# Moving the row-maximum products of an attention layer out from among the experts' first-layer products

## The chip, the cores and the metric

The program runs on one core of a Trainium2 chip. The metric is the device time of one execution in microseconds (us). The kernel before took 863.43 us (median of three runs, 860.52 to 863.92). Its engines are TensorE (PE in the profile, its weight loads PEld), VectorE (DVE), ScalarE (ACT), GpSimd (POOL) and SyncE (SP, which issues DMAs here).

## The reference, cut to what matters

One transformer layer on 4 x 1024 tokens of width 128: layer norm, causal attention with 16 heads of width 8, and beside it a mixture of 8 experts (128 to 512 to 128, exact gelu), of which each token takes two. The three parts are added.

```
xn = layernorm(x)
q, k, v = split(xn @ w_qkv); wei = softmax(mask(q @ k.T * 8**-0.5)); attn = (wei @ v) @ w_proj + b_proj
gates = top-2 softmax of xn @ Wg.T
h = gelu(xn @ W1[e] + b1[e]); o = h @ W2[e] + b2[e]; ffn = sum over e of gates[e] * o[e]
out = x + attn + ffn
```

The softmax subtracts each row's maximum before its exponential, so the kernel computes the scores twice: once with queries as rows, only for the maxima, and once with keys as rows, for the exponentials.

## The kernel before, in words

**Units.** Attention is cut into 16 units (4 batches x 4 groups of 4 heads). A unit has twelve steps (`SUB`, line 52), each a block of 128 keys by up to 512 queries. In a step TensorE makes the scores of 4 heads in two halves ("scores", line 766: two products into one of two pairs of PSUM banks), ScalarE takes the exponential (line 655), GpSimd zeroes what lies above the diagonal (line 568), and one step later TensorE multiplies by the values ("values", line 780, 8 products in the trace).

**Maxima.** For each unit there are 48 "max" parts (`MAXES` x 4 heads, line 58): one product of 32 rows (line 748) and its reduction on VectorE (lines 966, 970 and 971). They belong to the next unit: while unit n runs, the maxima of unit n+1 are made. After the first 16 and after the last of them, VectorE negates the maxima ("negate", line 909), and "rows" carries them into the operand of the next scores.

**Experts.** The tokens of the experts lie in 39 blocks of 256, spread over units 3 to 14: nine of these units have three blocks, three (6, 10 and 14) have four. Each unit opens with its blocks' first layer ("hidden", lines 702 to 704: 12 products of 256 columns into a pair of banks, the same two pairs that the scores use), and ScalarE takes gelu of them (line 667). Gelu after exponentials, and exponentials after gelu, each need a table load on ScalarE. The second layer ("down", line 838, 8 products in the trace) is spread over the steps, two per block; VectorE moves its result (line 1011), and "send" scatters it.

**PSUM.** Maxima, "down", "rows", "turn", "project", "columns", "qk" and "rows_in" all rotate through three banks (`aux`), in the order of the schedule. `aux_free` (line 691) makes TensorE wait, before each such part, until the part three places earlier has been moved out of its bank. TensorE runs its instructions in order, so all that stands behind such a wait stands too.

**Order.** One list, `SCHED` (line 240), gives the order on every engine. `unit_parts` (line 127) writes it: `todo` holds the maxima of the next unit, `take(count)` removes some of them, and what is left over is divided evenly over the steps by line 167. `row_phase` (line 116) places up to four maxima around the two halves of the scores, so that products of different 32-row strips lie side by side: a maximum, one half, two maxima, the other half, a maximum. Where no part of a step fills the whole array, "warm" (line 790) puts three products (6 in the trace) ahead of the next one.

In units 3 to 14 the list is: hidden, four or three maxima, hidden, the last values of the unit before, maxima, hidden, maxima; 12 of the 48 are gone by then, and each of the twelve steps takes three. Units 1 and 2 have no expert blocks; there each of the twelve steps takes four. Unit 15 has no maxima to make.

Of the kernel before, what the change touches and what calls it, by code (L numbers as in the profile page):

```python
# [69 lines left out]
def blocks_of(f):  # L70

    return range(FIRST[f], FIRST[f + 1])
# [43 lines left out]
def row_phase(n, s, maxima):  # L116


    low, high = [x for x in maxima if x[2] % HG < 2], [x for x in maxima if x[2] % HG >= 2]
    first = [(low, 1), (high, 0)] if len(low) >= len(high) else [(high, 0), (low, 1)]  # L120
    parts = []
    for beside, half in first:
        parts += beside[:1] + [("scores", n, s, half)] + beside[1:]
    return parts


def unit_parts(n):

    parts, f, nf = [], GROUP_OF.get(n), GROUP_OF.get(n + 1)
    ahead = [("max", n + 1, m) for m in range(NM)] if n + 1 < UNITS else []  # L130
    if n == 0:
        ahead = [("max", 0, m) for m in range(HALF_M, NM)] + ahead
    todo = list(ahead)

    def take(count):
        group, todo[:] = todo[:count], todo[count:]
        return group

    def after_maxima(group):

        out = []
        for x in group:
            if x[2] == HALF_M - 1 or x[2] == NM - 1:
                out.append(("negate", x[1], int(x[2] == NM - 1)))
        return out

    def late_values():
        if n > 0:
            parts.extend([("values", n - 1, NS - 1), ("evacuate", n - 1, 1)])

    if n >= 1 and n + 2 < UNITS:
        parts.append(("relay", n + 2))
    if f is not None:
        for b in blocks_of(f):
            parts.append(("hidden", f, b))
            if b - FIRST[f] == 1:
                late_values()
            group = take(12 // len(blocks_of(f)))
            parts.extend(group + after_maxima(group))
        if f + 1 < NGRP:  # L160
            parts.append(("load_up", f + 1))
    subs = [(b, u) for b in blocks_of(f) for u in range(BK // P)] if f is not None else []
    full_array = ("rows_in", "turn", "columns", "project", "qk", "down", "hidden")
    step_of = (2, 3, 4, 5, 7, 8) if len(subs) == 6 else range(2, 2 + len(subs))
    here = 0
    for s in range(NS):
        count = -(-len(todo) // (NS - s))
        if n == 0:
            count = 8 if s < 4 else 6
        group = take(count)  # L170
        if not any(x[0] in full_array for x in parts[here:]):
            parts.append(("warm", n, s))
        here = len(parts)
        parts.extend(row_phase(n, s, group[:4]))
        parts.extend(group[4:] + after_maxima(group))
        if s == 0 and f is None:
            late_values()
        if s > 0:
            parts.append(("values", n, s - 1))
        if s == 0 and n > 0:  # L180
            parts.append(("rows", n, 1))
        if s == 3 and n == 0:
            parts.append(("rows", 0, 1))
        if s == 7 and n + 1 < UNITS:
            parts.append(("rows", n + 1, 0))
        if s == 1 and n > 0:
            parts.append(("turn", n - 1, 1))
        if subs and s - 1 in step_of:
            parts.append(("send", f) + subs[step_of.index(s - 1)])
        if subs and s in step_of:  # L190
            parts.append(("down", f) + subs[step_of.index(s)])
        if s == 4:
            parts.append(("evacuate", n, 0))
        if s == 3 and n % G4 == 0 and n > 0:
            parts.append(("columns", n // G4 - 1, 1))
        if s == 6:
            parts.append(("turn", n, 0))
        if s in (5, 7) and (n == 6 or (n % G4 == 0 and n > G4)):
            parts.append(("project", 0 if n == 6 else n // G4 - 1, s // 2 - 2))
        if s in (2, 3, 4, 5) and n % G4 == 1 and n // G4 + 1 < B:  # L200
            parts.append(("qk", n // G4 + 1, s % 2, s // 2 - 1))
        if s == 8 and n % G4 == G4 - 1:
            parts.append(("columns", n // G4, 0))
        if s == 11 and n == UNITS - 1:
            parts.append(("project", B - 1, 0))
        if s == 9 and f is not None and f + 1 < NGRP:
            parts.append(("load_down", f + 1))
        if nf is not None and s == 7:
            parts.append(("load_rows", nf))
            if nf == 0:  # L210
                parts.extend([("reload",), ("load_up", 0), ("load_down", 0)])
        if nf is not None and s in (10, 11):
            parts.append(("rows_in", nf, s - 10))
        if n < 2:
            i = 4 + 30 * n + (5 * s + 1) // 2
            for x in range(i, 4 + 30 * n + (5 * s + 6) // 2):
                parts.append(("scatter", x, 0))
        if n == UNITS - 1 and s == 0:
            parts.extend(("fetch_back", b) for b in range(B))
        if n == UNITS - 1 and s in (4, 6, 8, 10):  # L220
            b = (4, 6, 8, 10).index(s)
            parts.append(("combine", b))
            if b < B - 1:
                parts.append(("store", b))
    return parts


def schedule():

    parts = setup_parts()  # L230
    for n in range(UNITS):
        parts += unit_parts(n)
    n = UNITS - 1
    parts += [("values", n, NS - 1), ("evacuate", n, 1), ("turn", n, 1),
              ("columns", B - 1, 1), ("project", B - 1, 1), ("store", B - 1)]
    scatters = iter([(t, k) for k in range(TOPK) for t in range(NT)])
    return [("scatter",) + next(scatters) if x[0] == "scatter" else x for x in parts]
# [829 lines left out]
```

How the kernel before makes its waits and increments, by code:

```python
def wait(eng, sem, value):  # L280
    if value > 0:
        eng.wait_ge(sem, value)
# [126 lines left out]
        @block.sync  # L410
        def _(sp):
            for b in range(B):
                sp.dma_start(xn[:, TPB * b:TPB * b + TPB, :], x_v[:, b]).then_inc(x_loaded[b], 16)
                if b == 0:
                    sp.dma_start(wall[:, 0:C], w_qkv[:, C:2 * C]).then_inc(w_loaded, 16)
                    sp.dma_start(wall[:, C:2 * C], w_qkv[:, 0:C]).then_inc(w_loaded, 16)
                    sp.dma_start(wall[:, 2 * C:3 * C], w_qkv[:, 2 * C:3 * C]).then_inc(w_loaded, 16)
            sp.dma_start(wp[:, :], w_proj).then_inc(p_loaded, 16)
            sp.dma_start(bp[:, :], b_proj.partition_broadcast(P)).then_inc(p_loaded, 16)
            sp.wait_ge(smallT_done, 1)
            sp.dma_start(b_scr[:, :, 0:CH].rearrange("e p c -> p e c"),
                         b1T.rearrange("p (e c) -> p e c", c=CH)).then_inc(b_stored, 16)
            sp.dma_start(b_scr[:, :, CH:CH + C], b2.unsqueeze(1).to_broadcast([E, P, C])).then_inc(b_stored, 16)
            experts = {}
            for part in SCHED:
                what = part[0]
                if what == "relay":
                    n = part[1]
                    i, rows = n % 3, slice(32 * (n % G4), 32 * (n % G4) + 32)
                    if n < 3:
                        sp.wait_ge(zeroed, 9)
                    else:
                        sp.wait_ge(sc_ready, both(PAIRI, n - 3, NS - 1))
                    if n % G4 == 0:
```

## Time and profile before

| | |
|---|---|
| median of three runs | 863.43 us (860.52 to 863.92) |
| the profiled execution | 866.94 us, span of its trace 865.2 us |
| busy share of the span | PE 85%, PEld 48%, DVE 64%, ACT 52%, POOL 33% |
| mean granted TensorE clock | 0.848 of 2.4 GHz |
| units 3 to 14 | 565.4 us in all, first at 260.2 us, last ends at 825.6 us |

All times below are us from the start of the span. A unit is read in two stretches: the front, from its first expert product to the scores of step 2, and the tail, from there to the first product of the next unit. A matmul's duration in the trace runs until its modelled end, so the distance from one start to the next is what a product costs in a row of them.

### The profile page before, as it was taken

The numbers are of one execution on the slowest core, as the hardware profiler recorded it, in microseconds if no ns is written. First come the engines' busy times: TensorE is split into PE (matmuls) and PEld (weight loads), VectorE is DVE, ScalarE is ACT, GpSimd is POOL, SyncE is SP. The second block draws the span as 40 slices with busy tenths as digits, with TensorE's granted clock in tenths as the row PEclk, the third lists the DMA queues.
The fourth block names the chain that finished last, engine by engine and source line by source line (L and its number), as shares of the span: only waits on it lengthen the run. The fifth ranks groups of instructions, "written<-read, shape, count | busy, mean of one in ns | idle before, by whom it ended". The sixth has DMA issues, their size and how long they took to land.

```text
span 865.2 us, 15136 instructions
## 1 busy us (share of the span) xinstructions
PE 739.7 (85%) x5021; PEld 419.3 (48%) x5021; DVE 556.7 (64%) x2164; ACT 449.4 (52%) x717; POOL 282.4 (33%) x454
## 2 busy tenths in 40 slices
PE   3683689988888989888998989879998989999995
PEld 2562344434435554544555555545554554546543
DVE  5649455555765677757667666756577667676656
ACT  2211232234455566646556665657566665666673
POOL 7102834565411333333232413222232323141421
PEclk9655555557996999999799989999699999897998
DMA  6998300211266150705234342506143433430064
GB/s 155 168 146 250 132 28 29 73 37 37 62 179 177 52 153 22 198 22 142 79 87 123 86 119 68 162 13 185 39 114 96 108 98 82 142 109 4 22 175 127
DMA packets 96261, 88.74 MB, mean 103 GB/s; under 512 B 8368, under 2 KB 83672, under 8 KB 96184
## 3 DMA queue, kind: packets, MB, share of 16 engines
q1 hardware_dynamic: 91432, 78.05, 35.4%
q0 software_dynamic: 4544, 9.35, 3.3%
q8 instruction: 40, 0.66, 0.3%
q10 hardware_dynamic: 208, 0.38, 0.2%
q14 instruction: 37, 0.30, 0.1%
HBM read 50.18 MB, written 21.32 MB: 83 GB/s over the span
## 4 chain that ended last, share of the span: by engine, by line
PE 65%; DVE 19%; SPq 4%; DMA 4%; ACT 3%; issue 3%; POOL 2%; ACTq 0%; DVEq 0%
PE ov L780 18%; PE aux L748 16%; PE aux L838 10%; PE aux L790 6%; DVE maxes L970 5%; SPq L449 3%; DVE junk L971 3%; PE sc L702 3%; DMA hid<-in_L_ffn_W 2%; PE aux L795 2%; DVE xrow L1024 2%; PE sc L703 2%; PE sc L704 2%; DVE maxes L966 2%; PE aux L818 1%
## 5 line engine op out<-in xcount | busy, mean ns | idle before, releaser
L655 ACT ACTIVATE probs<-sc 128x1024 f32<-128x1024 f32 (+3 forms) x384 | 295.3, 810 | 254.9 <-PE sc L766 253.3
L748 PE MATMUL aux<-kT,qT 32*128 32x512 f32 (+3 forms) x768 | 245.6, 484 | 64.7 <-DVE maxes L971 21.0
L568 POOL TENSOR_SCALAR_AFFINE_SELECT probs<-probs 128x256 f32<-128x256 f32 x256 | 103.8, 409 | 389.9 <-ACT probs L655 387.0
L966 DVE TENSOR_REDUCE maxes<-aux 128x1 f32<-128x512 f32 x256 | 163.4, 683 | 64.4 <-PE aux L748 61.1
L970 DVE TENSOR_REDUCE maxes<-aux 128x1 f32<-128x128 f32 (+2 forms) x384 | 161.1, 419 | 65.4 <-PE aux L748 64.4
L748 PEld LDWEIGHTS aux<-kT,qT 32*128 32x128 f32 x768 | 109.1, 205 | 178.3 <-DVE maxes L971 52.7
L780 PE MATMUL ov<-probs,v 128*32 128x512 f32 (+3 forms) x1536 | 188.9, 568 | 5.5 <-POOL probs L568 5.3
L766 PE MATMUL sc<-qT,kT 32*128 32x512 f32 (+3 forms) x768 | 170.0, 465 | 8.0 <-DMA qT<-mT 6.9
L971 DVE CUSTOM_DVE_ANT_0 junk<-aux,cst 128x128 f32<-128x128 f32 x512 | 140.3, 282 | 16.1 <-PE aux L748 15.1
L593 POOL DMA_INDIRECT ys<-ysb,back x78 | 75.9, 973 | 79.0 <-issue 45.7
L838 PEld LDWEIGHTS aux<-w2b,hid 128*128 128x128 f32 x624 | 80.3, 201 | 42.8 <-DVE maxes L971 30.4
L838 PE MATMUL aux<-w2b,hid 128*128 128x128 f32 x624 | 93.5, 295 | 0.0
L766 PEld LDWEIGHTS sc<-qT,kT 32*128 32x128 f32 x768 | 74.6, 202 | 12.2 <-DMA qT<-mT 6.8
L561 POOL DMA_INDIRECT xs<-xrow,posi x64 | 62.0, 968 | 39.5 <-ACT probs L655 25.8
L790 PEld LDWEIGHTS aux<-cst 128*128 128x128 f32 x342 | 56.2, 243 | 36.6 <-DVE maxes L971 15.2
L667 ACT ACTIVATE hid<-sc,bias 128x256 f32<-128x256 f32 x156 | 61.2, 475 | 24.4 <-PE sc L704 24.0
L1011 DVE TENSOR_TENSOR ysb<-aux,bias 128x128 f32<-128x128 f32 x78 | 22.7, 292 | 79.5 <-PE aux L838 78.1
L790 PE MATMUL aux<-cst 128*128 128x128 f32 x342 | 67.7, 348 | 4.3 <-DVE maxes L971 4.3
L780 PEld LDWEIGHTS ov<-probs,v 128*32 128x32 f32 x1536 | 31.9, 114 | 50.6 <-issue 36.4
L702 PE MATMUL sc<-xsh,w1b 128*128 128x256 f32 x156 | 48.8, 313 | 0.0
L703 PE MATMUL sc<-xsl,w1b 128*128 128x256 f32 x156 | 44.9, 288 | 0.0
L704 PE MATMUL sc<-xsh,w1b 128*128 128x256 f32 x156 | 44.8, 287 | 0.0
(117 smaller groups left out, 640.6 us busy)
## 6 DMA issues: line engine op xcount, KB each, us to landing
w1b<-w_scr SPq DMA_DIRECT2D x39, 512.0 KB, 4.3
w2b<-in_L_ffn_W SPq DMA_DIRECT2D x39, 256.0 KB, 3.6
xs<-ysb SPq DMA_DIRECT2D x6, 838.5 KB, 20.4
xrow<-in_L_attn_x SPq DMA_DIRECT2D x8, 512.0 KB, 6.6
kT<-kqh SPq DMA_DIRECT2D x32, 128.0 KB, 2.6
qT<-kqh SPq DMA_DIRECT2D x32, 128.0 KB, 2.6
w_scr<-w1b SPq DMA_DIRECT2D x8, 512.0 KB, 2.7
xsin<-xs SPq DMA_DIRECT2D x9, 387.0 KB, 3.8
```

Source lines behind the costliest of these rows:

```text
L568: nc.gpsimd.affine_select(out=block_, in_=block_, compare_op=ALU.is_ge, fill=0.0, base=0, pattern=[[0, 2], [1, P]], channel_multiplier=-1) ...
L593: nc.gpsimd.indirect_dma_start(out=ys[:, :], out_offset=bass.IndirectOffsetOnAxis(ap=back[:, f % 2, i:i + 1], axis=0), in_=ysb[:, i, :], i ...
L655: nc.scalar.activation(probs[:, s % 2, 2 * half:2 * half + 2, 0:cols], pair(part)[:, :, 0:cols], ACT.Exp).then_inc(sc_done, 1)
L702: nc.tensor.matmul(out_, wh_, mh, start=True, stop=False)
L748: nc.tensor.matmul(bank(part)[:, 0:cols], qT[n % 3][rows, P * i:P * i + P], kT[n % 3][rows, k0:k0 + cols], start=True, stop=True).then_inc ...
L766: last_ = nc.tensor.matmul(pair(part)[:, h % 2, 0:cols], kT[n % 3][rows, P * j:P * j + P], qT[n % 3][rows, q:q + cols], start=True, stop=True)
L780: last_ = nc.tensor.matmul(ov[32 * h:32 * h + 32, W - cols:W], v[:, at:at + 32], probs[:, s % 2, h, 0:cols], start=(j == 0), stop=(j == (3 ...
L790: nc.tensor.matmul(bank(unit)[:, 0:P], ident, upper, start=True, stop=True)
L838: last_ = nc.tensor.matmul(bank(part)[:, 0:C], hid[:, i, ch, P * u:P * u + P], w2b[i][:, ch, :], start=(ch == 0), stop=(ch == CH - 1))
L966: nc.vector.reduce_max(maxes[:, i, slot, h:h + 1], bank(part)[:, 0:cols], axis=AX.X).then_inc(aux_d, 1)
L970: nc.vector.reduce_max(maxes[:, i, other, h:h + 1], bank(part)[:, 0:cols - P], axis=AX.X)
L971: nc.vector.tensor_tensor_reduce(out=junk[:, AUXI[part] % 3, :], in0=bank(part)[:, cols - P:cols], in1=cmask, scale=1.0, scalar=LOW, op0=A ...
```

## The change

The two lines that put maxima after each "hidden" part are gone. All 48 maxima stay in `todo`, and line 167 gives each of the twelve steps four of them. `row_phase` now always sees two of the lower and two of the upper 32-row strips. The negation of the first 16 maxima moves from step 1 to step 3; that of the last stays in step 11. Units 0, 1, 2 and 15 are as before, and no product, reduction or DMA is added or dropped.

```diff
             parts.append(("hidden", f, b))
             if b - FIRST[f] == 1:
                 late_values()
-            group = take(12 // len(blocks_of(f)))
-            parts.extend(group + after_maxima(group))
         if f + 1 < NGRP:
             parts.append(("load_up", f + 1))
```

## Rows read from the trace of the kernel before

**Rows 1.** The page: busy time by engine, and the chain that ended last.
```profile
PE 739.7 (85%) x5021; PEld 419.3 (48%) x5021; DVE 556.7 (64%) x2164; ACT 449.4 (52%) x717; POOL 282.4 (33%) x454
PE 65%; DVE 19%; SPq 4%; DMA 4%; ACT 3%; issue 3%; POOL 2%; ACTq 0%; DVEq 0%
```

**Rows 2.** Busy time by stretch: unit 7's experts, its steps 0 and 1, its tail.
```profile
core 0: us, PE busy (x) PEld busy (x) DVE busy (x) ACT busy (x) POOL busy (x), PEclk, DMA share, GB/s
456.30:465.53 9.23, 7.68 (x61) 5.96 (x60) 5.76 (x36) 6.96 (x16) 0.39 (x2) 1.00 0.76 191
465.53:470.92 5.39, 4.92 (x34) 2.43 (x35) 4.62 (x18) 4.78 (x6) 1.27 (x4) 1.00 0.47 151
470.92:499.10 28.18, 26.43 (x219) 13.77 (x219) 19.81 (x71) 16.73 (x24) 10.77 (x19) 1.00 0.24 67
```

**Rows 3.** Busy time by stretch: the nine fronts of three blocks, their sum.
```profile
734.70:751.80 17.10, 15.14 (x93) 9.52 (x92) 11.26 (x58) 11.73 (x21) 2.02 (x6) 0.82 0.62 181
sum 151.70, PE 131.33 PEld 84.14 DVE 101.97 ACT 105.61 POOL 23.29; mean PE 14.59 PEld 9.35 DVE 11.33 ACT 11.73 POOL 2.59
```

**Rows 4.** Timeline of PE in unit 7's first expert block (start, us, idle before).
```profile
456.30 0.37 PE L702 MATMUL sc<-xsh,w1b 128*128 128x256 f32 x1
457.68 0.28 PE L704 MATMUL sc<-xsh,w1b 128*128 128x256 f32 x1
457.89 1.03 PE L748 MATMUL aux<-kT,qT 32*128 32x128 f32 x4
```

**Rows 5.** Timeline of ACT in unit 7's front.
```profile
456.97 1.28 ACT L667 ACT_TABLE_LOAD   x1
458.26 1.57 ACT L667 ACTIVATE hid<-sc,bias 128x256 f32<-128x256 f32 x4
462.02 0.60 ACT L676 COPY ot<-ov 128x512 f32<-128x512 f32 x1
463.82 1.57 ACT L667 ACTIVATE hid<-sc,bias 128x256 f32<-128x256 f32 x4 [1.20 <-PE sc L704]
465.41 1.28 ACT L655 ACT_TABLE_LOAD   x1
```

**Rows 6.** Timeline of ACT in the front of unit 10, with four blocks.
```profile
598.61 3.25 ACT L667 ACTIVATE hid<-sc,bias 128x256 f32<-128x256 f32 x8
604.56 1.57 ACT L667 ACTIVATE hid<-sc,bias 128x256 f32<-128x256 f32 x4 [0.41 <-PE sc L704]
```

**Rows 7.** Timeline of PE, unit 2, step 6: four maxima.
```profile
239.32 0.50 PE L748 MATMUL aux<-kT,qT 32*128 32x512 f32 x1
240.60 0.50 PE L748 MATMUL aux<-kT,qT 32*128 32x512 f32 x1 [0.55 <-DVE maxes L966]
241.03 1.07 PE L780 MATMUL ov<-probs,v 128*32 128x512 f32 x8
```

**Rows 8.** Timeline of DVE in the same step.
```profile
239.86 2.48 DVE L966 TENSOR_REDUCE maxes<-aux 128x1 f32<-128x512 f32 x4 [1.99 <-PE aux L748]
```

**Rows 9.** Timeline of PE, unit 7, step 6: three maxima.
```profile
482.39 0.94 PE L748 MATMUL aux<-kT,qT 32*128 32x256 f32 x2
483.27 1.07 PE L780 MATMUL ov<-probs,v 128*32 128x512 f32 x8
```

**Rows 10.** Busy time by stretch: unit 2, steps 6 and 10, sum of steps 2 to 10.
```profile
239.32:242.62 3.30, 2.75 (x24) 1.07 (x23) 2.48 (x4) 1.94 (x2) 0.00 (x0) 1.00 0.00 0
252.94:256.01 3.07, 2.41 (x22) 1.06 (x21) 2.48 (x4) 1.09 (x2) 0.82 (x2) 1.00 1.22 291
sum 29.10, PE 24.69 PEld 12.21 DVE 21.36 ACT 14.90 POOL 4.04; mean PE 2.74 PEld 1.36 DVE 2.37 ACT 1.66 POOL 0.45
```

**Rows 11.** Busy time by stretch: unit 13, steps 6 and 10, sum of steps 2 to 10.
```profile
762.49:764.96 2.47, 2.47 (x20) 0.95 (x20) 1.80 (x8) 1.93 (x2) 0.96 (x1) 1.00 0.00 0
773.95:775.87 1.92, 1.92 (x22) 0.88 (x21) 1.39 (x3) 1.08 (x2) 1.57 (x3) 1.00 1.15 317
sum 24.07, PE 23.71 PEld 12.46 DVE 16.68 ACT 14.87 POOL 9.68; mean PE 2.63 PEld 1.38 DVE 1.85 ACT 1.65 POOL 1.08
```

**Rows 12.** Timelines of PE: a warm part, a down part, and what follows each.
```profile
248.69 0.94 PE L790 MATMUL aux<-cst 128*128 128x128 f32 x6
249.55 0.44 PE L748 MATMUL aux<-kT,qT 32*128 32x384 f32 x1
...
478.33 1.16 PE L838 MATMUL aux<-w2b,hid 128*128 128x128 f32 x8
479.42 0.38 PE L748 MATMUL aux<-kT,qT 32*128 32x256 f32 x1
```

**Rows 13.** Busy time by stretch: step 2 of units 10 and 11, unit 1's cold part.
```profile
613.23:617.93 4.70, 4.70 (x24) 2.56 (x24) 2.04 (x6) 1.10 (x2) 0.82 (x2) 0.50 0.02 5
661.13:664.06 2.93, 2.69 (x27) 1.50 (x26) 1.98 (x7) 1.20 (x2) 0.82 (x2) 1.00 0.01 3
166.00:206.40 40.40, 36.92 (x170) 16.03 (x169) 19.96 (x84) 17.51 (x25) 22.46 (x28) 0.54 0.14 43
```

## The prediction

> **What bounds the kernel now.** I read the page first: TensorE is busy 85% of the span and holds 65% of the chain that ended last, VectorE 64% and 19% [rows 1]. That names no stage, so I then read busy time by stretch. In unit 7 the experts take 9.23 us with TensorE busy 7.68 of them, the tail 28.18 us with TensorE busy 26.43 and VectorE only 19.81 [rows 2]. So in the tail TensorE runs almost without a gap and VectorE has slack; in the front neither is full. What ends last in the front is read from ScalarE's timeline: table load, gelu by block, a copy, a table load, exponentials, with a wait of 1.20 us before the third gelu, which TensorE ends [rows 5].
>
> The part that matters most is what a step with four maxima costs, and this trace has such steps: units 1 and 2 have no expert blocks, and each of their steps takes four. They are the measured twin of the changed units, if the clock is the same, which it is in steps 2 to 10 of unit 2 (1.00) [rows 10].
>
> **Part 1, removed from the front.** Twelve products leave the stretch between the expert blocks. One block is 12 products whose starts span 456.30 to 457.68, so about 0.12 us each and 1.45 us a block [rows 4]. Three blocks and a last "values" would then need about 5 us of TensorE where the stage takes 9.23 [rows 2]. That gain of some 4 us is not all kept, because the two score pairs are the blocks' outputs too, and gelu frees them. ScalarE's chain in unit 7: first gelu 458.26 to 459.83 [rows 5]. After the change the second block is there by about 459.4 (456.30 + 2 x 1.45 + 0.2), so its gelu runs 459.83 to 461.40, the copy of 0.60 to 462.00, and the third gelu (its block may start when the first pair is free, 459.83, and needs 1.65) to 463.57. Before it ended at 463.82 + 1.57 = 465.39 [rows 5]. Gain: 1.8 us. All behind it (table load of 1.28, exponentials, selection, values of step 0) is the same chain, and TensorE, whose three products a step no longer stand in the way, waits for it; so step 2 starts 1.8 us earlier. With four blocks ScalarE was nearly gapless already: the first two gelus end at 601.86, and copy, third and fourth then end at 601.86 + 0.60 + 3.14 = 605.6 instead of 604.56 + 1.57 = 606.13 [rows 6]: gain 0.5 us. Together 9 x 1.8 + 3 x 0.5 = 18 us. Bounds: 0 (the dip of the clock grows by as much) to 4 us a unit, 48 us (all of TensorE's gap).
>
> **Part 2, added to the steps.** For TensorE the fourth product itself costs nothing: it lies on a strip of 32 rows beside others. For VectorE it is a reduction: 2.48 us for four of 512 columns, 0.62 each [rows 8], into slack. What costs is the bank. With three banks in rotation, the fourth maximum takes the bank of the first of the same step, and waits until that one is computed, read and released. Unit 2's step 6 shows it: first maximum at 239.32, its reduction from 239.86, the fourth at 240.60 after an idle of 0.55 put down to VectorE, values only at 241.03 [rows 7, 8]. That is 1.71 us from the step's start. With three maxima the values of the same step begin 0.88 us after the step's start (482.39 to 483.27) [rows 9]. What stands behind the fourth maximum on TensorE are the values, then "down" or "warm" and the next step's scores, so ScalarE and GpSimd get these later by the same amount. The tails of these two steps are alike (values, turn), and the steps last 3.30 against 2.47 us [rows 10, 11]; step 10 (values, rows_in) lasts 3.07 against 1.92. Nothing hides it, since TensorE was gapless there.
>
> Over steps 2 to 10, unit 2 takes 29.10 us and unit 13, a plain unit of three blocks, 24.07 [rows 10, 11]: 5.03 more. Unit 2 has "warm" where the changed units have six "down" parts. Warm costs 0.86 (248.69 to 249.55), down 1.09 (478.33 to 479.42) [rows 12]; six times 0.23 is 1.4 to add: 6.4. In step 11 the third maximum already waits for rows_in's evacuation, and the fourth waits one reduction more, about 0.65 [rows 8]. Plain units so grow by 7.1 us. In units with "qk" (5 and 9) and where "columns" or "project" already delay the third maximum, the fourth adds about one reduction instead of the whole wait; over the twelve I take 6.5, that is 78 us. Bounds: 5.0 (the raw difference of the nine steps) to 7.1, 60 to 85 us. Moving the first negation from step 1 to step 3 is within unit 2's rows already (its step 4), and costs nothing by itself; its "rows" follows only at step 7.
>
> The Trainium skill, TensorEngine Tiling (Array Packing), PSUM Bottleneck, says that splitting the array into strips speeds up TensorE but not the emptying of PSUM. Read as a throughput rule it would let this change pass: VectorE's 21.36 us in unit 2's nine steps are less than unit 13's 24.07, and by it the result would be the third rival's 845 us below. The trace shows a stall all the same, by order and not by throughput [rows 7].
>
> **The sum.** -18 + 78 = +60 us. The profiled execution took 866.94 us, and by its own time the changed kernel takes 927. The median of the runs is 3.5 us lower, 863.43; +60 gives **923 us**. With the two pairs of bounds that are likely together (front gain 10 to 30, tails 60 to 85) its own range is 893 to 938.
>
> **Rivals.** *The clock stays low longer* (slower still). Each front but unit 7's ends in a stretch at 1.2 GHz: unit 13's front shows a mean granted clock of 0.82, and the nine last 151.70 / 9 = 16.9 us in the mean against unit 7's 14.62 at 1.00 [rows 2, 3]. It follows steps 0 and 1, where TensorE does little. The steps with four maxima leave more gaps to it. For: unit 1, with four a step, ran 40.4 us at a mean of 0.54 [rows 13]. Against: unit 2 held 1.00 with the same steps [rows 10]. Price: a cold step 2 takes 4.70 against 2.93 us [rows 13], so 38% of cold time is lost; ten us more of it in each of twelve units cost 12 x 3.8 = 46 us: 969 us. The Trainium skill, TensorE: Matmul & The Clock Gate, A second HAM failure mode, tells of kernels whose clock swings because TensorE idles briefly between groups as it cycles through PSUM banks. By that rule this rival would be the forecast; the trace has one unit on its side and one against.
>
> *The dip goes.* The expert blocks now stand back to back, and the clock may hold through steps 0 and 1. Price: 16.9 - 14.6 = 2.3 us in eleven units, 25 us: 898 us. Against: TensorE then waits in step 0 for the third gelu, from about 461.5 (459.83 + 1.65) to 463.6, so the stretch with little work begins earlier rather than going.
>
> *The fourth maximum finds its bank free* (faster). VectorE has no more backlog from the experts and 8 us of idle time in a tail [rows 2]; if the reductions of a step's first maximum ended before TensorE comes to the fourth, the steps would keep their length and only the front's 18 us would count: 845 us. It decides against me if the steps grow by less than 18 / 12 = 1.5 us a unit. Against: the reduction of 0.62 can only begin when the product's 0.50 is done, and the fourth comes up 0.9 us after the first; and unit 2's nine steps together are 5.03 us longer [rows 10, 11].
>
> **Chances.** Forecast 0.57, clock stays low 0.20, dip goes 0.17, bank free 0.06. The range 892 to 965 takes in the forecast, the dip's case and the milder half of the low clock. A measurement of this kernel tells about 0.5%, 4 us, from no change. Faster by over that holds the bank-free case, 0.05; within it the little that lies between that and the dip's, 0.03; slower 0.92.
>
> **What would show it.** Right: in the tails of units 3 to 14, a fourth line 748 product in each step with an idle time put down to VectorE's maxima of the same step; step 6 at about 3.3 and step 10 at about 3.1 us; plain tails from 27 to 34 us; third gelus without a wait for TensorE, fronts 1 to 2 us shorter. Wrong: steps of 2.5 us with four maxima, or fronts shorter by 4 us and more; a mean granted clock below 0.8 would be the low-clock rival.

## The result and the profile after

The changed kernel takes **948.19 us** (median of ten runs, 940.30 to 956.18) against 860.48 us for the kernel before (ten runs, 855.97 to 863.92): 1.102 times as long, 95% interval 1.097 to 1.106. Slower, as forecast, and inside the range; the point, 923 us, was 25 us too low. Medians here and below are of all runs, while ratios and intervals leave out runs over 1.5% slower than the fastest of their kernel. The profiled execution took 945.05 us, span 943.3 us; that of before had 866.94 us, so the two traces differ by 78 us where the medians differ by 88. The lines of kernel.py from the change on are lower by two in the changed kernel: 746 is before's 748, 778 its 780, and so on; other kernels below have shifts of their own.

The page of the changed kernel, busy time by engine and the chain that ended last:
```profile
PE 794.3 (84%) x5021; PEld 449.1 (48%) x5021; DVE 555.7 (59%) x2164; ACT 448.1 (47%) x717; POOL 281.4 (30%) x454
...
PE 58%; DVE 16%; ACT 10%; issue 5%; SPq 5%; DMA 3%; POOL 2%; ACTq 0%; DVEq 0%
```
Same counts of instructions as in [rows 1], VectorE's work the same (555.7 against 556.7), yet ScalarE has come onto the chain with 10% (3% before), and TensorE is busy 55 us longer. The same work keeps TensorE busy longer if the granted clock is lower, or if products that lay beside others now run alone. Both come up below; the clock is read first.

Busy time by stretch, kernel before: units 3 to 14 whole, and the sum of their twelve tails (columns as in [rows 2]; the seventh figure is the mean granted clock):
```profile
260.23:825.64 565.41, 516.48 (x3824) 296.26 (x3822) 378.88 (x1481) 347.42 (x553) 163.60 (x289) 0.93 0.34 96
...
sum 361.32, PE 337.68 PEld 180.82 DVE 241.74 ACT 201.14 POOL 132.62; mean PE 28.14 PEld 15.07 DVE 20.14 ACT 16.76 POOL 11.05
```
The same of the changed kernel, with the sum of the nine fronts of three blocks between them:
```profile
256.48:903.30 646.82, 570.53 (x3825) 323.96 (x3824) 378.16 (x1482) 346.08 (x553) 162.68 (x288) 0.86 0.30 84
...
sum 136.14, PE 114.64 PEld 79.79 DVE 41.06 ACT 104.59 POOL 19.75; mean PE 12.74 PEld 8.87 DVE 4.56 ACT 11.62 POOL 2.19
...
sum 462.83, PE 413.90 PEld 214.94 DVE 322.02 ACT 201.75 POOL 136.26; mean PE 34.49 PEld 17.91 DVE 26.84 ACT 16.81 POOL 11.35
```
All of the loss lies in the changed units, 565.4 to 646.8 us. Fronts of three blocks gained 15.6 us ([rows 3] 151.70), all twelve fronts 20 us (646.82 - 462.83 = 184.0 against 565.41 - 361.32 = 204.1); the tails lost 101.5 us. The mean granted clock of these units fell from 0.93 to 0.86. The trace's record has two levels, 2.4 and 1.2 GHz (1.00 and 0.50), so the low one was on for about 2 x 0.07 x 565 = 80 us before and 2 x 0.14 x 647 = 180 us after; the trace's own record of the clock sums to 83 and 175 us.

Not all tails grew alike. Those of units 5 and 9, the two whose steps hold "qk" parts, grew most. The tail of unit 5, before and in the changed kernel:
```profile
371.35:405.34 33.99, 28.80 (x230) 15.07 (x230) 22.06 (x73) 18.54 (x27) 10.73 (x19) 1.00 0.25 69
...
375.15:421.18 46.03, 39.71 (x240) 20.73 (x240) 28.54 (x100) 18.63 (x27) 11.36 (x20) 0.83 0.19 52
```
It is 12.0 us longer, and the clock, which it had held before, fell in it.

Steps 2, 4, 6 and 10 of unit 13 in the changed kernel, busy time by stretch:
```profile
815.45:820.92 5.47, 5.42 (x27) 2.85 (x27) 2.80 (x14) 1.19 (x2) 0.81 (x2) 0.50 0.00 0
824.41:827.70 3.29, 2.98 (x26) 1.79 (x26) 3.08 (x8) 2.42 (x3) 0.96 (x1) 1.00 0.15 46
830.76:834.04 3.28, 2.96 (x23) 1.13 (x22) 2.77 (x5) 1.94 (x2) 0.96 (x1) 1.00 0.06 20
844.83:847.90 3.07, 2.41 (x23) 1.07 (x23) 2.48 (x4) 1.08 (x2) 1.21 (x3) 1.00 0.41 117
```
Steps 6 and 10 are, to 0.02 us, unit 2's of [rows 10] (3.30 and 3.07), and not unit 13's own of [rows 11] (2.47 and 1.92). In step 6 TensorE is busy 2.96 us where it was 2.47, at the same clock: that part of its longer busy time is not the clock. Step 2 is the other half of the story: 5.47 us at a clock of 0.50.

Timeline of TensorE in step 6 of unit 7, changed kernel (start, us, idle before):
```profile
506.38 0.94 PE L746 MATMUL aux<-kT,qT 32*128 32x512 f32 x2
...
507.64 0.49 PE L746 MATMUL aux<-kT,qT 32*128 32x512 f32 x1 [0.32 <-DVE maxes L964]
508.06 1.06 PE L778 MATMUL ov<-probs,v 128*32 128x512 f32 x8
```
The fourth maximum at 507.64, 1.27 us after the step's start (506.37), idle time put down to VectorE's maxima, and the values at 1.69: the wait of [rows 7], now in every changed unit.

Timelines of the front of unit 7, changed kernel; first TensorE (a product of the experts, then what steps 0 and 1 wait for), then ScalarE's second and third gelu and its table load; last, busy time by stretch of the whole front:
```profile
477.84 0.41 PE L702 MATMUL sc<-xsh,w1b 128*128 128x256 f32 x1
...
484.02 0.50 PE L764 MATMUL sc<-qT,kT 32*128 32x512 f32 x2 [1.17 <-ACT hid L665]
...
486.35 0.53 PE L764 MATMUL sc<-qT,kT 32*128 32x384 f32 x2 [0.60 <-ACT probs L653]
...
487.43 0.57 PE L746 MATMUL aux<-kT,qT 32*128 32x256 f32 x1 [0.55 <-ACT mT L642]
...
488.04 1.93 PE L778 MATMUL ov<-probs,v 128*32 128x512 f32 x8
```
```profile
480.43 1.57 ACT L665 ACTIVATE hid<-sc,bias 128x256 f32<-128x256 f32 x4 [0.57 <-PE sc L702]
...
482.40 1.57 ACT L665 ACTIVATE hid<-sc,bias 128x256 f32<-128x256 f32 x4
483.98 1.28 ACT L653 ACT_TABLE_LOAD   x1
```
```profile
475.79:490.96 15.17, 12.86 (x83) 8.91 (x81) 4.62 (x29) 11.66 (x21) 1.63 (x4) 0.74 0.59 168
```
The third gelu no longer waits for TensorE ([rows 5]: 1.20 us); TensorE waits for it instead, 1.17 us, and then for the exponential and the copy of the maxima. The clock is low at both ends of this stretch: the experts' products last 0.41 us (0.28 in [rows 4]), so that the second gelu still waits 0.57 us for them, and the values at 488.04 last 1.93 (1.07 in [rows 9]). This front takes 15.17 us at a mean clock of 0.74; before it took 9.23 + 5.39 = 14.62 at 1.00 [rows 2].

### The profile page after: what moved, and what is told of

Same layout as the page of the kernel before. It is cut to its first block, busy times and chain, and to the rows that moved or that the text cites. A ratio compares the mean times of both kernels' runs of the same rounds, so it can differ in the third digit from the quotient of the medians.

```text
span 943.3 us, 15136 instructions
## 1 busy us (share of the span) xinstructions
PE 794.3 (84%) x5021; PEld 449.1 (48%) x5021; DVE 555.7 (59%) x2164; ACT 448.1 (47%) x717; POOL 281.4 (30%) x454
## 4 chain that ended last, share of the span: by engine, by line
PE 58%; DVE 16%; ACT 10%; issue 5%; SPq 5%; DMA 3%; POOL 2%; ACTq 0%; DVEq 0%
PE ov L778 17%; PE aux L746 15%; PE aux L836 9%; DVE maxes L968 4%; PE aux L788 4%; DVE maxes L964 4%; ACT hid L665 3%; SPq L447 3%; PE aux L793 3%; ACT probs L653 3%; DVE junk L969 2%; DMA hid<-in_L_ffn_W 2%; DVE xrow L1022 1%; PE sc L702 1%; PE sc L701 1%
## 5 line engine op out<-in xcount | busy, mean ns | idle before, releaser
L746 PE MATMUL aux<-kT,qT 32*128 32x512 f32 (+3 forms) x768 | 272.9, 496 | 77.0 <-DVE maxes L964 23.4
L746 PEld LDWEIGHTS aux<-kT,qT 32*128 32x128 f32 x768 | 121.4, 212 | 208.2 <-DVE maxes L964 52.9
L778 PE MATMUL ov<-probs,v 128*32 128x512 f32 (+3 forms) x1536 | 195.7, 586 | 4.0 <-POOL probs L566 3.9
L764 PE MATMUL sc<-qT,kT 32*128 32x512 f32 (+3 forms) x768 | 176.5, 480 | 25.5 <-ACT hid L665 13.3
L964 DVE TENSOR_REDUCE maxes<-aux 128x1 f32<-128x512 f32 x256 | 158.9, 682 | 42.9 <-PE aux L746 40.3
L836 PEld LDWEIGHTS aux<-w2b,hid 128*128 128x128 f32 x624 | 88.0, 218 | 47.3 <-DVE maxes L969 32.3
L836 PE MATMUL aux<-w2b,hid 128*128 128x128 f32 x624 | 102.5, 314 | 0.0
L788 PE MATMUL aux<-cst 128*128 128x128 f32 x342 | 61.3, 325 | 0.0
L700 PE MATMUL sc<-xsh,w1b 128*128 128x256 f32 x156 | 53.0, 340 | 2.1 <-ACT hid L665 2.1
L701 PE MATMUL sc<-xsl,w1b 128*128 128x256 f32 x156 | 50.4, 323 | 0.0
L702 PE MATMUL sc<-xsh,w1b 128*128 128x256 f32 x156 | 50.3, 322 | 0.0
```

The lines of the kernel that those rows point to most:

```text
L746: nc.tensor.matmul(bank(part)[:, 0:cols], qT[n % 3][rows, P * i:P * i + P], kT[n % 3][rows, k0:k0 + cols], start=True, stop=True).then_inc ...
L764: last_ = nc.tensor.matmul(pair(part)[:, h % 2, 0:cols], kT[n % 3][rows, P * j:P * j + P], qT[n % 3][rows, q:q + cols], start=True, stop=True)
L778: last_ = nc.tensor.matmul(ov[32 * h:32 * h + 32, W - cols:W], v[:, at:at + 32], probs[:, s % 2, h, 0:cols], start=(j == 0), stop=(j == (3 ...
L788: nc.tensor.matmul(bank(unit)[:, 0:P], ident, upper, start=True, stop=True)
L836: last_ = nc.tensor.matmul(bank(part)[:, 0:C], hid[:, i, ch, P * u:P * u + P], w2b[i][:, ch, :], start=(ch == 0), stop=(ch == CH - 1))
L964: nc.vector.reduce_max(maxes[:, i, slot, h:h + 1], bank(part)[:, 0:cols], axis=AX.X).then_inc(aux_d, 1)
```

## The experiments

Theory A: the fourth maximum waits for the bank of the first of its step. Theory B: the steps are long because the clock stays low. Theory C: the fourth product itself costs TensorE its place. Times are medians of four runs (ten for the warm parts in the kernel before), ratios against runs of the kernel before on the same chip. "Cold" is the time at the low clock in units 3 to 14.

### Half of the change

```diff
-            group = take(12 // len(blocks_of(f)))
+            group = take(2)
```


> Half of the change: two maxima stay behind each expert block, so that in units of three blocks steps 0 to 5 take four and steps 6 to 11 three (with four blocks, steps 0 to 3 take four). Theory A (the fourth maximum waits for the bank of the first of its step): step 6 of unit 7 lasts about 2.5 us as with three, step 4 about 3.3 us as with four; the whole comes to about 885 to 905 us. Theory B (what was added is a clock that stays low longer, the steps are long for that): steps with three and with four have the same length where the granted clock is 1.00, and the time follows the cold time alone. Theory C (the fourth product itself costs TensorE its place): as A in the steps, so this run does not tell A from C.

Measured: 882.19 us, ratio 1.023 (1.017 to 1.030), a little under the 885 to 905 of theory A. Step 4 of unit 7 in the kernel before (three maxima), then its steps 4 (four maxima) and 6 (three) in this one, busy time by stretch:
```profile
477.00:479.42 2.42, 2.42 (x26) 1.60 (x25) 2.18 (x4) 1.86 (x3) 1.61 (x2) 1.00 0.08 27
...
478.16:481.14 2.98, 2.76 (x26) 1.78 (x26) 2.00 (x7) 2.40 (x3) 1.36 (x2) 1.00 0.13 44
...
484.62:487.09 2.47, 2.47 (x22) 0.95 (x21) 1.80 (x8) 1.93 (x2) 0.96 (x1) 1.00 0.03 7
```
At the same clock the step with three keeps the 2.47 us of [rows 11], the step with four is 0.56 us longer than before's 2.42. The expected 3.3 us was too much, as two of this step's four reductions are of 128 columns. Theory B alone falls, since it has steps of equal clock keep their length. Cold time was 151 us.

### The fourth maximum behind the values

```diff
-        parts.extend(row_phase(n, s, group[:4]))
-        parts.extend(group[4:] + after_maxima(group))
+        late = group[3:] if f is not None else []
+        parts.extend(row_phase(n, s, group[:3] if late else group[:4]))
...
             parts.append(("values", n, s - 1))
+        if late:
+            parts.extend(late + after_maxima(group))
```


> The change, with the fourth maximum of each step of units 3 to 14 moved behind the values, so that TensorE has other work while the first maximum's bank is emptied. Theory A: the values of step 6 start 0.9 us after the step's start instead of 1.7, the fourth product then costs its own 0.4 to 0.5 us, step 6 comes to about 2.9 us instead of 3.3, and the whole to 905 to 925 us. Theory C: the fourth product costs what it cost before or more, now that it lies beside nothing: 945 us or above. Theory B: steps at a granted clock of 1.00 keep their length.

Measured: 952.09 us, 1.104 (1.096 to 1.112): no gain. Units 3 to 14 whole and step 6 of unit 7, busy time by stretch:
```profile
256.79:909.34 652.55, 605.81 (x3826) 342.84 (x3824) 386.19 (x1481) 347.28 (x553) 162.88 (x288) 0.81 0.29 83
...
515.49:518.39 2.90, 2.90 (x23) 1.14 (x22) 2.66 (x5) 1.94 (x2) 0.96 (x1) 1.00 0.07 23
```
Where the clock is whole, step 6 takes the 2.90 us that theory A asked for, with no idle time of TensorE left. But the clock was low for 247 us, mean 0.81. The step's forecast held and the whole's missed. The whole alone would fit theory C (945 us or above), but C has no room for a step that gets 0.37 us shorter.

### Two warm parts behind the experts

```diff
+        parts.extend([("warm", n, 100), ("warm", n, 101)])
         if f + 1 < NGRP:
             parts.append(("load_up", f + 1))
```


> The change, with two more warm parts (12 products in the trace, some 1.7 us) behind the last expert block of each unit, where TensorE waits for the third gelu. Theory B (the clock makes the loss): the low clock of steps 1 and 2 goes, and most of the loss with it: about 880 us. Theory A (the bank wait makes most of it, the clock some 20 to 30 us): steps 3 to 11 keep their length, steps 1 and 2 fall from 4.6 and 5.5 to about 3.3 and 3.6 us, 910 to 925 us. If the clock falls all the same, nothing is gained.

Measured: 915.63 us, 1.064 (1.057 to 1.072). Units 3 to 14 whole, the sum of the tails, and step 2 of unit 7:
```profile
254.70:872.72 618.02, 552.34 (x3968) 329.22 (x3968) 377.19 (x1482) 344.88 (x552) 163.42 (x289) 0.93 0.31 88
...
sum 444.09, PE 392.10 PEld 203.83 DVE 324.29 ACT 201.92 POOL 137.89; mean PE 32.67 PEld 16.99 DVE 27.02 ACT 16.83 POOL 11.49
...
479.43:482.95 3.52, 3.12 (x26) 1.68 (x25) 2.71 (x14) 1.19 (x2) 0.81 (x2) 1.00 0.00 0
```
The mean clock is back at before's 0.93 (cold 88 us), step 2 falls from 5.47 to 3.52, steps 4, 6 and 10 keep their length, and 33 us are gone by the medians, 29 of them in these units by the traces. At the clock of before, then, the change costs 618.0 - 565.4 = 53 us in these units: the tails lose 83 and the fronts gain 30. That is theory A's share. The clock's is about 30 us, an estimate from this one run, since the warm parts may have cost some time of their own.

### Shorter reductions

```diff
-                        nc.vector.reduce_max(maxes[:, i, slot, h:h + 1], bank(part)[:, 0:cols], axis=AX.X).then_inc(aux_d, 1)
+                        nc.vector.reduce_max(maxes[:, i, slot, h:h + 1], bank(part)[:, 0:P if n - 1 in GROUP_OF else cols], axis=AX.X).then_inc(aux_d, 1)
...
-                            nc.vector.reduce_max(maxes[:, i, other, h:h + 1], bank(part)[:, 0:cols - P], axis=AX.X)
+                            nc.vector.reduce_max(maxes[:, i, other, h:h + 1], bank(part)[:, 0:min(P, cols - P) if n - 1 in GROUP_OF else cols - P],
+                                                 axis=AX.X)
```


> The change, with VectorE's reductions of the maxima made in units 3 to 14 cut to the first 128 columns of what they read (part of each row's maximum is left out; the products on TensorE stay whole). Theory A: the bank of the first maximum comes free sooner by what the reduction loses, about 0.4 us for 512 columns, step 6 falls from 3.3 to about 2.9 us and the whole to 900 to 920 us. Theory C (TensorE's own cost of a fourth product): step 6 stays at 3.3 us and the time within 1%. Theory B: steps at a clock of 1.00 keep their length.

Measured: 902.51 us, 1.045 (1.039 to 1.052). Step 6 of unit 7 by stretch:
```profile
491.64:494.53 2.89, 2.89 (x23) 1.14 (x22) 1.33 (x5) 1.94 (x2) 0.96 (x1) 1.00 0.06 21
```
and TensorE's timeline of it:
```profile
492.52 0.49 PE L746 MATMUL aux<-kT,qT 32*128 32x512 f32 x1
492.94 1.07 PE L778 MATMUL ov<-probs,v 128*32 128x512 f32 x8
```
VectorE alone was relieved, and TensorE's step fell by 0.38 us (from 506.37 to 509.64, 3.27): theory C in its strict form falls. Yet the step is still 0.42 us longer than with three maxima, without any idle time: the fourth product starts 0.88 us after the step's start, behind the third, and has 492.52 to 492.94 to itself. This run leaves open whether that is the product's own price or the bank's; the next one tells.

### The values between the halves

```diff
     for beside, half in first:
         parts += beside[:1] + [("scores", n, s, half)] + beside[1:]
+        parts += between if half == first[0][1] else []
...
+        between = [("values", n, s - 1)] if s > 0 and f is not None else []
-        parts.extend(row_phase(n, s, group[:4]))
+        parts.extend(row_phase(n, s, group[:4], between))
...
-        if s > 0:
+        if s > 0 and not between:
             parts.append(("values", n, s - 1))
```


> The change, with the values of the step before placed between the two halves of a step's scores in units 3 to 14 (maximum, half, maximum, values, maximum, half, maximum). Theory A: the waits of the third and the fourth maximum for their banks fall under the values; steps 6 and 8 come to 2.5 to 3.0 us instead of 3.3 and 3.8, step 11 to about 2.7 instead of 3.3, the whole to 870 to 900 us, near the kernel before. Theory C: the steps keep their length, since every product is still there: 940 us or above.

Measured: 886.18 us, 1.032 (1.026 to 1.037). TensorE in step 6 of unit 7:
```profile
483.50 1.06 PE L780 MATMUL ov<-probs,v 128*32 128x512 f32 x8
484.49 0.49 PE L748 MATMUL aux<-kT,qT 32*128 32x512 f32 x1
484.49 0.50 PE L766 MATMUL sc<-qT,kT 32*128 32x512 f32 x2
484.50 0.50 PE L748 MATMUL aux<-kT,qT 32*128 32x512 f32 x1
484.94 0.66 PE L795 MATMUL aux<-cst,ot 128*128 128x128 f32 x4
```
With its bank free in time, the fourth maximum (484.50) starts beside the third and the scores (484.49), and the next part follows 0.45 us later, as after any such group. So the product costs nothing of its own while it lies beside others; the 0.42 us above were the bank too, since a fourth that comes late runs alone. So theory A accounts for both halves of the 0.8 us, and of these 0.23 remain here (step 6: 483.07 to 485.77, 2.70 us). Most of that is a wait of the next step's first product for VectorE:
```profile
485.76 0.38 PE L748 MATMUL aux<-kT,qT 32*128 32x256 f32 x1 [0.17 <-DVE maxes L966]
```
Cold time was 133 us, 50 us above the kernel before, so part of what this kernel still loses against it goes with the clock.

### The same in the kernel before

> The kernel before, with the same placing of the values between the halves. Theory A: of the third maximum's waits those for rows_in, qk, columns and project go (about 1.0 us in step 11 of twelve units, 1.0 in four steps of units 5 and 9, 0.3 to 0.4 in a dozen others), some 20 to 25 us: 835 to 845 us. If splitting the scores costs TensorE the overlap of the strips, nothing is gained.

Measured: 873.04 us, 1.014 (1.009 to 1.019): a miss. The tails of units 3 to 14 gained 2.6 us only (step 11 shorter, but step 10 of unit 7 longer, 1.92 to 2.40, and steps 5 and 8 too), the clock fell to a mean of 0.90, and the fronts lost 14 us. What brought the clock down was not found.

### Warm parts in the kernel before, alone and with the values between

> The kernel before, with two more warm parts behind the last expert block of each unit. If low work in steps 0 and 1 is what lets the clock fall, the cold time of units 3 to 14 (83 us in the trace of before) falls, and up to 25 us go: 838 to 855 us. If the added products delay step 0 by their own 1.7 us without holding the clock: 865 to 880 us.

> The kernel before with both: values between the halves and two more warm parts behind the expert blocks. If both gains are real and apart, 815 to 830 us; if the warm parts only cost time, 840 to 860 us.

Measured: 859.45 us, 0.998 (0.995 to 1.001), and 852.25 us, 0.986 (0.980 to 0.992). Units 3 to 14 whole and the nine fronts, warm parts alone:
```profile
255.84:818.17 562.33, 501.80 (x3968) 299.55 (x3968) 379.23 (x1486) 348.06 (x553) 163.75 (x289) 0.98 0.34 97
...
sum 152.59, PE 128.05 PEld 91.17 DVE 97.30 ACT 105.62 POOL 20.96; mean PE 14.23 PEld 10.13 DVE 10.81 ACT 11.74 POOL 2.33
```
The clock holds (0.98; cold 24 us for 83), and nothing is won: the fronts take 152.59 us, 151.70 in [rows 3]. Here the warm parts lie on the path, where in the changed kernel TensorE waits anyway. So the warm parts alone came out between the two cases of their expectation: the clock was held, as the first has it, and no time was won. With the values between, the tails take 349.1 us for 361.3 and the fronts 204.6 for 204.1; the 852.25 us lie in the second case.

### The fourth behind the values, with warm parts

> The change with the fourth maximum behind the values and, besides, two warm parts behind the last expert block. In the run with the first of these alone each step at a granted clock of 1.00 got shorter as theory A says (step 6: 2.90 us for 3.29), but the clock was low for 247 us of units 3 to 14 instead of 175 and the whole did not gain. If theory A is right and the clock alone ate the gain, the warm parts bring the cold time to 90 us or less and the whole to 875 to 895 us, well below the 916 us of the warm parts alone. If something else ate it: 915 us or above.

Measured: 923.22 us, 1.075 (1.067 to 1.082): a miss. In units where the clock held, the two together work: unit 7's steps 6 and 10 take 2.89 and 2.47 us. But in units 4, 6, 13 and 14 it fell in the front and stayed low for 14 to 27 us, in unit 9 for 10 us in the midst of its steps; cold 130 us. That the clock ate the gain is what the trace shows; why these units did not recover as those of the run with warm parts alone did stays open.

### Chosen steps; one warm part; the last block without maxima

```diff
...
+        swap = s in (2, 3, 4, 7, 11) or (s in (5, 6) and n % G4 == 1) or (s == 9 and n % G4 == 3) or \
+            (s in (6, 8) and (n == 6 or n % G4 == 0))
+        between = [("values", n, s - 1)] if swap and f is not None else []
...
```


> The kernel before with two warm parts behind the last expert block and the values between the halves only in steps whose third maximum waits for a bank that something else than a maximum holds (steps 2, 3, 4, 7 and 11, in some units 5, 6, 8 or 9). Against the run with the values between everywhere (852 us) steps 1, 5, 8, 9 and 10 get back 0.25, 0.23, 0.13, 0.13 and 0.48 us in twelve units, 14 us: 835 to 843 us.

> The same with one warm part instead of two. The first exponential waited 0.83 us for the second warm part, so fronts get 0.8 us shorter, 10 us in all: 825 to 833 us, if the clock still holds; if it falls in the fronts again, 845 to 860 us.

> The kernel with two warm parts and chosen steps, and without the maxima behind the last expert block of a unit: steps 0 and 1 take five or four each instead, where ScalarE is what ends last, and all others three as before. If the front's gain of the change (the third gelu 1.8 us earlier) comes without its cost, fronts get 1.5 us shorter: 815 to 830 us. If the fourth maximum in steps 0 and 1 costs as in the others, 835 us or above.

Measured: **831.90 us**, 0.968 (0.961 to 0.974); 847.62 us, 0.985 (0.978 to 0.992); 877.55 us, 1.020 (1.013 to 1.028). Units 3 to 14 whole, first with two warm parts and the sum of their tails:
```profile
255.64:790.01 534.37, 493.52 (x3969) 296.48 (x3969) 381.52 (x1486) 348.75 (x553) 164.07 (x289) 1.00 0.36 102
...
sum 337.55, PE 330.83 PEld 179.73 DVE 248.04 ACT 201.20 POOL 133.91; mean PE 27.57 PEld 14.98 DVE 20.67 ACT 16.77 POOL 11.16
```
then with one:
```profile
255.12:806.33 551.21, 514.47 (x3897) 305.83 (x3897) 382.76 (x1486) 348.85 (x553) 164.06 (x289) 0.93 0.34 99
```
The first beats both kernels and its own forecast by 3 us: cold time 3 us, and tails of 337.6 us for before's 361.3. Leaving one warm part out, 0.86 us a unit of filler, lets the clock fall again in steps 0 to 2 of nine of the twelve units (cold 82 us) and costs 16 us, the second case of its expectation. The last kernel, from its first expert product to step 0, took 8.8 us instead of 10.7 in unit 7, as meant. But step 1 took 4.6 to 5.9 us instead of 2.2, with more maxima and, in unit 7, at a mean clock of 0.51 (cold 117 us in all). That is the second case of its expectation (835 us or above), 48 us above the first. Most of the 46 us that it takes longer than the first kernel would be the clock and not the bank: 114 us more of cold time, a third of it lost as in the changed kernel (30 of 92 us), make an estimated 37.

## Why the prediction was right, and where it fell short

*What bounds the kernel, and the twin.* Right. Units 1 and 2 as a measured twin gave the steps to 0.02 us.

*Part 1, the fronts: 18 us forecast, 20 measured.* The third gelu no longer waits for TensorE and TensorE waits for it, as described, and fronts of three blocks gave 15.6 for 16.2, those of four 4.5 for 1.5. But that the sums agree is luck. Unit 7, on whose rows the 1.8 us were worked out, got a front 0.55 us longer, at a mean clock of 0.74 for 1.00. Its third gelu ended 0.9 us sooner, counted from the first product, and not 1.8; and behind the gelu, where the text had "the same chain", it took 7.0 us to step 2 instead of 5.5. The other fronts had been at the low clock for a part before already, and gave more. With the warm parts, at the cold time of before, the twelve gain 30.

*Part 2, the steps: 78 us forecast, 101.5 measured.* At the clock of before it is 83 (tails 444.1 for 361.3). This is the term that was mis-sized, and the reason is the clock: the sum left it as in the kernel before, and the 92 us of added cold time (175 for 83) are worth about 30 in fronts and tails, by the run with the warm parts. The spread over units was wrong too: units 5 and 9, with "qk", were to grow by less than plain ones and grew by 12 us each, plain units 7, 11 and 13 by 8 to 9. The text also said that the product itself costs TensorE nothing; true only while the bank is free in time, since a late one runs alone for 0.42 us. The sum did not suffer, as unit 2's rows hold both.

*The rivals.* The low clock, given 0.20, came in part: about 30 of its 46 us. What it named as evidence for itself, more gaps in the steps with four maxima, was mostly not where it happened: steps 4 to 10 of plain units ran at 1.00, with the bank wait in each. It fell at the start of the experts, after step 11, and in steps 0 to 2, where TensorE waits for ScalarE. The exception are units 5 and 9, where it fell three times in the steps with and after "qk" (3.4 us each); whether the fourth maxima brought that about stays open. Nor does TensorE "do little" in steps 0 and 1 of before by the row that the text had: it is busy 4.92 of 5.39 us in unit 7 [rows 2], the one front without the dip. The Trainium skill, TensorE: Matmul & The Clock Gate, A second HAM failure mode, tells of brief idling between groups that cycle through banks; by that the bank waits would do it. The plain units do not bear that out (3.28 us at 1.00 with the wait), and with the waits taken away or shortened the mean went to 0.81 (fourth behind the values) or 0.88 (shorter reductions), so it does not follow them. "The dip goes" came the other way round: from step 0 to step 2 unit 7 took 8.7 us (482.29 to 490.96) for 5.4, with 2.3 us of waits for ScalarE in it. "The bank is free" fell by every step read. The run with shorter reductions relieved VectorE alone and won 46 us (cold 148 us for 175, so about 9 of them by the clock), though VectorE was busy only 322 of 463 us in the tails: what it held up was the order. The Trainium skill, TensorEngine Tiling (Array Packing), PSUM Bottleneck, says that strips speed up TensorE and not the emptying of PSUM; that run agrees.

## What to carry to other kernels

Count the producers that run back to back against the banks that they rotate through. Here one more than the banks, four for three, made each group wait until a bank had been emptied, and all that stood behind it in order with it: 0.8 us a step, though VectorE was idle 30% of the tails. Work that fits into the wait takes it away (the values between two halves, 62 us in the changed kernel, a part of it by the clock), but choose the places one by one. In the kernel before it lost 1.4% when put everywhere, won 1.4% with the clock held by warm parts, and won 3.2% in chosen steps with them. Give the granted clock a term of its own in the sum, and look at what TensorE does in each wait; moving dense work together makes the stretch beside it emptier.

## What the runs showed of the hardware that was not expected

A filler of 0.86 us per unit decided the clock in the kernel with chosen steps: 1.00 in the mean of units 3 to 14 with two warm parts, 0.93 with one, 831.9 against 847.6 us. And a low clock can outlast what brought it: with the fourth maximum behind the values it stayed low for 20 us and more at a time in six units, through steps that ran at 1.00 elsewhere. What sets its end there was not found.
